# Routed tiles of a mixture of experts: TensorE takes each expert's weights by register, in place of VectorE's copies

## The edit

VectorE no longer copies the weights of either layer; it still copies the bias. TensorE reads the experts of a block of four tiles into registers of its own, at the head of each block, and addresses the weights where they lie, by a register. The two semaphores of the copies and the rings go. The table is moved by one entry, so that both engines read it from their own offset. VectorE's order in a step becomes: the turned rows, then the bias of the same tile.

```diff
-            def take_first(t, k, e):
+            def take_bias(t, k, e):
                 n = k % UNROLL
-                if from_tile(t, k, 2):
-                    dve.wait_ge(r_up, t + (k - 1))
-                v.tensor_copy(w1_now[:, n % 2, :], w1hl[:, bass.ds(e, 1), :]).then_inc(r_first, 1)
                 if from_tile(t, k, UNROLL):
                     dve.wait_ge(r_act, t + (k + 1 - UNROLL))
                 v.tensor_copy(b1_now[:, n, :], p_("b1")[:, bass.ds(e * HC + NS * HC, HC)]).then_inc(r_bias, 1)
-            def take_second(t, k, e):
-                n = k % UNROLL
-                if from_tile(t, k, 2):
-                    dve.wait_ge(r_down, t + (k - 1))
-                v.tensor_copy(w2_now[:, n % 2, :], w2_raw[:, bass.ds(e + NS, 1), :]).then_inc(r_second, 1)
             def routed(t, k, experts):
                 if inside(t, k + 1):
-                    take_first(t, k + 1, experts[k + 2])
                     copy_turned(t, k + 1)
+                    take_bias(t, k + 1, experts[k + 1])
                 if isinstance(t, int) and t + k == 0:
                     shared_base(len(JOBS) - 2)
-                if inside(t, k - 1):
-                    take_second(t, k - 1, experts[k])
...
-            def first_layer(t, k):
+            def first_layer(t, k, e):
                 pe.wait_ge(r_xgT, t + (k + 1))
-                pe.wait_ge(r_first, t + (k + 1))
...
-                    high, low = w1_now[:, n % 2, ch * P:ch * P + P], w1_now[:, n % 2, H + ch * P:H + ch * P + P]
+                    high, low = (w1hl[:, bass.ds(e, 1), half * H + ch * P:half * H + ch * P + P] for half in range(2))
                     mm(o, high, xgT[:, n, 0, :], start=True, stop=False)
                     mm(o, high, xgT[:, n, 1, :], start=False, stop=False)
                     last = mm(o, low, xgT[:, n, 0, :], start=False, stop=True)
...
-            def second_layer(t, k):
+            def second_layer(t, k, e):
                 pe.wait_ge(r_act, t + (k + 1))
-                pe.wait_ge(r_second, t + (k + 1))
...
-                    last = mm(o, hs[:, n, c128], w2_now[:, n % 2, c128], start=ch == 0, stop=ch == HC - 1)
+                    last = mm(o, hs[:, n, c128], w2_raw[:, bass.ds(e + NS, 1), c128], start=ch == 0, stop=ch == HC - 1)
...
+            def experts_from(t):
+                return load(mybir.EngineType.PE, expert_i[0:1, bass.ds(t, UNROLL + 2)], UNROLL + 2, NE - 1)
+
+            pe.wait_ge(tiles_done, 2)
+            pe.wait_ge(wlo_done, NE)
             turn_rows(0, 0)
             shared_back(len(JOBS) - 2)
-            tile_steps(pe, routed)
+            tile_steps(pe, routed, experts_from)
```

More of the change, by code:

```diff
@@ L153, in program @@
         tile_f, tile_i = sb("tile_f", [1, 2, ENTRIES]), sb("tile_i", [1, ENTRIES], I32)
-        expert_i = sb("expert_i", [1, ENTRIES + 2], I32)
+        expert_i = sb("expert_i", [1, ENTRIES + 3], I32)
         end_f, end_i = sb("end_f", [1, NE]), sb("end_i", [1, NE], I32)
@@ L162, in program @@
         yg = pq[:].rearrange("p s k t -> p (s k t)")[:, 0:UNROLL * D].rearrange("p (n d) -> p n d", n=UNROLL)
-        w1_now = gs[:].rearrange("p s k t -> p (s k t)").bitcast(F16).rearrange("p (n h) -> p n h", n=2)
-        w2_now = gd[:].rearrange("p s k t -> p s (k t)")
         b1_now = sb("b1_now", [P, UNROLL, HC])
@@ L209, in program @@
         s_yg = [sem(f"s_yg{n}") for n in range(UNROLL)]
-        r_turned, r_num, r_xgT, r_up, r_act, r_down, r_y, r_row, r_seen, r_first, r_bias, r_second = (
+        r_turned, r_num, r_xgT, r_up, r_act, r_down, r_y, r_row, r_seen, r_bias = (
             sem(n) for n in ("r_turned", "r_num", "r_xgT", "r_up", "r_act", "r_down", "r_y", "r_row", "r_seen",
-                             "r_first", "r_bias", "r_second"))
+                             "r_bias"))
         summed_done = sem("summed_done")
@@ L874, in tiles @@
                 if phase == 0:
-                    v.memset(expert_i[:, 0:ENTRIES + 2:ENTRIES + 1], 0)
+                    v.memset(expert_i[:, 0:2], 0)
+                    v.memset(expert_i[:, ENTRIES + 2:ENTRIES + 3], 0)
                     step(ts(taken[:], tl_sum[:], float(EARLY), None, ALU.min))
                     tt(used[:, 0:NE], taken[:, 1:NE + 1], taken[:, 0:NE], ALU.subtract)
-                v.tensor_copy(expert_i[:, 1 + first:1 + end], tile_f[:, 0, j_all])
+                v.tensor_copy(expert_i[:, 2 + first:2 + end], tile_f[:, 0, j_all])
                 v.tensor_copy(tile_i[:, j_all], tile_f[:, 1, j_all]).then_inc(tiles_done, 1)
@@ L1016, in take_first @@
                 v.tensor_copy(b1_now[:, n, :], p_("b1")[:, bass.ds(e * HC + NS * HC, HC)]).then_inc(r_bias, 1)
-            def take_second(t, k, e):
-                n = k % UNROLL
-                if from_tile(t, k, 2):
-                    dve.wait_ge(r_down, t + (k - 1))
-                v.tensor_copy(w2_now[:, n % 2, :], w2_raw[:, bass.ds(e + NS, 1), :]).then_inc(r_second, 1)
             def routed(t, k, experts):
                 if inside(t, k + 1):
-                    take_first(t, k + 1, experts[k + 2])
                     copy_turned(t, k + 1)
+                    take_bias(t, k + 1, experts[k + 1])
                 if isinstance(t, int) and t + k == 0:
                     shared_base(len(JOBS) - 2)
-                if inside(t, k - 1):
-                    take_second(t, k - 1, experts[k])
             def experts_from(t):
-                return load(mybir.EngineType.DVE, expert_i[0:1, bass.ds(t, UNROLL + 2)], UNROLL + 2, NE - 1)
-            take_first(0, 0, experts_from(0)[1])
+                return load(mybir.EngineType.DVE, expert_i[0:1, bass.ds(t + 2, UNROLL + 1)], UNROLL + 1, NE - 1)
             copy_turned(0, 0)
+            take_bias(0, 0, experts_from(0)[0])
             tile_steps(dve, routed, experts_from)
@@ L1267, in second_layer, with routed @@
                     c128 = slice(ch * P, ch * P + P)
-                    last = mm(o, hs[:, n, c128], w2_now[:, n % 2, c128], start=ch == 0, stop=ch == HC - 1)
+                    last = mm(o, hs[:, n, c128], w2_raw[:, bass.ds(e + NS, 1), c128], start=ch == 0, stop=ch == HC - 1)
                 last.then_inc(r_down, 1)
-            def routed(t, k, _):
+            def routed(t, k, experts):
                 if inside(t, k + 1):
@@ L1275, in routed @@
                 if inside(t, k):
-                    first_layer(t, k)
+                    first_layer(t, k, experts[k + 2])
                 if inside(t, k - 2):
-                    second_layer(t, k - 2)
+                    second_layer(t, k - 2, experts[k])
+            def experts_from(t):
+                return load(mybir.EngineType.PE, expert_i[0:1, bass.ds(t, UNROLL + 2)], UNROLL + 2, NE - 1)
+            pe.wait_ge(tiles_done, 2)
+            pe.wait_ge(wlo_done, NE)
             turn_rows(0, 0)
             shared_back(len(JOBS) - 2)
-            tile_steps(pe, routed)
+            tile_steps(pe, routed, experts_from)
             pe.wait_ge(r_act, TILES)
```

## The program it belongs to

```python
gates = xf @ rW + rb                                  # 2048 x 8
topk_vals, topk_idx = jax.lax.top_k(gates, 2)         # two of eight experts for each token
...
h = _gelu(jnp.einsum('td,edh->eth', xf, W1) + b1[:, None, :])   # 128 -> 512
y = jnp.einsum('eth,ehd->etd', h, W2) + b2[:, None, :]          # 512 -> 128
moe = jnp.einsum('te,etd->td', w, y)                  # w is zero but for the two chosen
```

## Where the time went without the edit

| What | Value |
|---|---|
| median of three runs | 207.28 us (206.44 to 207.54) |
| the profiled execution's own time | 207.59 us |
| span of the profile | 205.7 us |
| busy TensorE matmul, weight load | 168.4 us (82%), 124.4 us (60%) |
| busy VectorE, ScalarE, GpSimd | 142.3 us (69%), 109.9 us (53%), 119.7 us (58%) |
| granted TensorE clock | 0.972 of full speed over the span, 1.00 in the routed tiles |
| VectorE's copy of first-layer weights (L1013), 39 times | 16.5 us, 424 ns each |
| VectorE's copy of second-layer weights (L1022), 39 times | 19.0 us, 486 ns each |

### One profiled run, no edit

The page is one execution under the profiler, slowest core; times in us unless marked ns, Lnnn a source line. Parts: engine busy times, 40 slices in busy tenths (PEclk is TensorE's granted clock), DMA queues, the critical chain, the costliest instruction groups (busy, mean ns, idle before and its releaser), DMA issues.

```text
span 205.7 us, 5098 instructions
## 1 busy us (share of the span) xinstructions
PE 168.4 (82%) x1360; PEld 124.4 (60%) x1360; DVE 142.3 (69%) x602; ACT 109.9 (53%) x297; POOL 119.7 (58%) x166
## 2 busy tenths in 40 slices
PE   0541767759969699997696699999999999989993
PEld 0221555535545335443343599999999999964592
DVE  2999999999896833889643976776676667510073
ACT  2191313454625334477242588888888888864300
POOL 3535458775267883778775047777777777771000
PEclk9999999996999979999699999999999999999998
DMA  6938994001003021011351123222222222000953
GB/s 193 339 135 266 343 396 142 25 27 32 25 5 97 31 79 42 26 52 52 94 131 62 31 65 82 77 77 77 77 71 72 63 67 64 28 20 9 299 193 114
DMA packets 22528, 20.99 MB, mean 102 GB/s; under 512 B 3112, under 2 KB 17756, under 8 KB 22514
## 3 DMA queue, kind: packets, MB, share of 16 engines
q1 hardware_dynamic: 17568, 14.76, 23.7%
q0 software_dynamic: 2272, 4.24, 6.2%
q10 hardware_dynamic: 2674, 1.83, 2.8%
HBM read 13.87 MB, written 6.35 MB: 98 GB/s over the span
## 4 chain that ended last, share of the span: by engine, by line
PE 55%; DVE 31%; issue 5%; POOL 3%; ACT 2%; DMA 1%; DVEq 1%; POOLq 0%
PE psY L1268 9%; PE psG L1268 9%; PE psY L1145 7%; DVE h L804 2%; PE psA L1145 2%; PE psU L1126 2%; DVE xh L798 2%; PE psU L1256 2%; PE psU L1255 2%; PE psU L1254 2%; PE psU L1128 2%; PE psU L1127 2%; DVE pq L776 2%; DVE stats L677 2%; DMA fst<-in_first 1%
## 5 line engine op out<-in xcount | busy, mean ns | idle before, releaser
L487 POOL DMA_INDIRECT expert_results<-pq,to_row x39 | 39.1, 1002 | 21.6 <-issue 11.4
L432 POOL DMA_INDIRECT expert_rows<-rows,pos x32 | 33.4, 1044 | 10.5 <-issue 8.7
L549 ACT ACTIVATE hs<-psU,par 128x512 f32<-128x512 f32 x32 | 21.9, 687 | 24.9 <-PE psU L1128 24.9
L609 ACT ACTIVATE hs<-psU,b_now 128x128 f32<-128x128 f32 x80 | 22.8, 368 | 7.9 <-PE psU L1256 7.7
L1145 PE MATMUL psY<-hs,w_raw 128*128 128x512 f32 x46 | 24.6, 623 | 0.0
L1013 DVE COPY gs<-w1hl 128x1024 f16 x39 | 16.5, 424 | 9.3 <-issue 8.5
L1268 PE MATMUL psY<-gd,hs 128*128 128x128 f32 x160 | 22.2, 281 | 0.0
L1087 PE MATMUL psA<-CTga,gd 128*128 128x128 f32 x64 | 13.0, 366 | 10.6 <-POOL gd L397 8.9
L1268 PE MATMUL psG<-gd,hs 128*128 128x128 f32 x152 | 21.0, 281 | 0.0
L1022 DVE COPY gd<-w_raw 128x512 f32 x39 | 19.0, 486 | 2.0 <-PE psG L1268 1.0
L1268 PEld LDWEIGHTS psY<-gd,hs 128*128 128x128 f32 x160 | 19.4, 192 | 0.0
(11 more groups left out here) (239 smaller groups left out, 449.3 us busy)
## 6 DMA issues: line engine op xcount, KB each, us to landing
w_raw<-in_w SPq DMA_DIRECT2D x20, 256.0 KB, 6.7
xg<-expert_rows SPq DMA_DIRECT2D x39, 65.0 KB, 1.8
mtab<-modulation SPq DMA_DIRECT2D x8, 256.0 KB, 4.6
w_raw<-expert_results SPq DMA_DIRECT2D x8, 256.0 KB, 4.7
x_sb<-in_x SPq DMA_DIRECT2D x4, 256.0 KB, 5.4
rows<-rows SPq DMA_DIRECT2D x8, 128.0 KB, 2.2
out<-w_raw ACTq DMA_DIRECT2D x8, 128.0 KB, 1.9
expert_results<-pq,to_row POOLq DMA_INDIRECT x39
```

What stands on the lines that cost most here:

```text
L432: g.indirect_dma_start(rows_dram, bass.IndirectOffsetOnAxis(ap=pos[:, n:n + 1], axis=0), rows[:, i, k, :], None).then_inc(s_sent[q >= EARL ...
L487: g.indirect_dma_start(back_dram, bass.IndirectOffsetOnAxis(ap=to_row[:, n:n + 1], axis=0), yg[:, n, :], None, bounds_check=T * TOPK - 1, ...
L549: s.activation(hs[:, u % 4, :], sharedU[u % 2][:], ACT.Gelu, bias=p_("b1")[:, r:r + 1], scale=1.0 / WSCALE).then_inc(act_done, 1)
L609: last = s.activation(hs[:, n, ch * P:ch * P + P], routedU[n][:, ch * P:ch * P + P], ACT.Gelu, bias=b1_now[:, n, ch:ch + 1], scale=1.0 / W ...
```

## Timing with the edit

The kernel now needs 10.8% more time.

The changed kernel took 229.55 us (median of four runs, 227.94 to 230.51) against 207.09 us before: the ratio is 1.1079, with a 95% interval of 1.100 to 1.1159, which is 22.3 us more. That is slower, as forecast, but by 2.6 times the 8.7 us that were forecast; it lies inside the wide range.

A forecast was written before the change was run, and what follows sets the result against it. The prediction took TensorE's stream of matmuls to bound the kernel. From 207.3 us it took off 1 for the head and added 4 for table reads and 6 for addresses: about 216 us, range 206.5 to 233.

The forecast's parts named there:

- TensorE's matmuls bound the routed tiles, and VectorE's copies lie beside the path: Steady stretch: TensorE busy all 10.00 us of 10, VectorE 6.82; removing copies frees nothing on the path except at the head.
- About 1 us comes back at the head of the routed tiles: Head of the tiles: TensorE waited 1.1 and 0.7 us for turned rows behind the weight copy; about 1 us returns.
- The table read leaves 0.4 us idle in each of ten blocks: Block heads: TensorE's table read, partly hidden behind the queued second layer, leaves about 0.4 us per block, 4 us.
- An address instruction costs half of the 55 ns between two matmuls: First layer: twelve matmuls 0.33 us longer, half hidden behind the fp32 second layer; 0.15 us over 39 tiles, 6 us.
- The sum adds the read and the addresses: Whole kernel: 207.3 - 1 + 4 + 6, about 216 us, with table read and addresses as separate terms.
- upward case: Routed tiles: an address of 60 ns that nothing hides costs 0.7 us per tile, 28 us in all.
- likeliest one: Whole kernel: about 216 us; the chance of slower by over 0.5% was put at 0.75.
- the gain at the head: Head of the tiles: about 1 us of TensorE's wait for the turned rows comes back.
- the address term: Routed tiles: working out weight addresses adds 0.15 us per tile over 39 tiles, 6 us.

## Afterwards

### Why the prediction got the side right and the size wrong

The main cause of the loss is the work of TensorE's own sequencer: twelve register instructions per tile that work out where an expert's weights lie, together with a read of the expert table into registers for every four tiles. With both kept, the kernel was 22.3 us slower (ratio 1.1079); with the read gone (addresses from the loop's counter instead) and two address instructions per tile left (all matmuls of a layer taking the same columns), it took 206.01 us against 206.34 before (ratio 0.9998, 0.9948 to 1.0048), though the copies were gone and the weights still came by register. The trace of the changed kernel holds this work on TensorE's queue: 468 address instructions, twelve for each of the 39 tiles, of 0.046 us each, and ten reads of 0.82 us (median).

- *TensorE's matmuls bound the routed tiles, and VectorE's copies lie beside the path.* Right. VectorE's busy time fell from 142.3 to 113.3 us with the change and nothing came back: the kernel without the read and with two addresses per tile kept the 1.73 us tile of before.
- *About 1 us comes back at the head of the routed tiles, where TensorE waited for the turned rows behind VectorE's weight copy.* Wrong, by the whole term. Without the copies, and without TensorE's read, TensorE still waited 1.0 and 0.8 us there, against 1.1 and 0.7 before. The chain of waits shows what is left on VectorE: its own reads of the table for the bias (0.80 and 1.17 us of the chain) and the sum of the shared experts (0.76 us), which stand ahead of the rows that TensorE needs. The two reads at the head took 2.73 us in all in place of 1.87, which the prediction did not foresee; why stays open.
- *The table read leaves 0.4 us idle in each of ten blocks, 4 us, the rest hidden behind the queued second layer.* About right for the read alone: put into the kernel before, it cost 2.6 us (ratio 1.0125) and 0.47 us in a block. It does not hold beside the address instructions: on top of those the read lengthened a block by 0.95 us, and the changed kernel's TensorE stood idle for 0.82 us at a head. Less was queued to hide it: with fixed addresses a read starts 1.1 us before the second layer ahead of it ends (132.1 and 133.24 us), in the changed kernel 0.3 us before (149.2 and 149.46 us).
- *An address instruction costs half of the 55 ns between two matmuls, and half of that is hidden behind the fp32 second layer: 0.15 us per tile, 6 us.* This is the step that failed: the price and the hiding. The address instructions alone, in 32 of the 39 tiles, cost 10.6 us (ratio 1.0516). Between nine instructions per tile (the second layer's four matmuls sharing one address) and twelve, a steady tile goes from 1.73 to 1.98 us, so three of them take at least 0.25 us, an estimate of 0.08 us or more for each in place of 0.028 (the instruction itself is recorded at 0.046). The second layer hides them only as long as the sequencer is ahead. With nine per tile it is ahead again after two tiles of a block and the kernel took 214.9 us; with twelve it never is, and each tile waits 0.2 us between its layers.
- *The sum adds the read and the addresses.* It left out that each takes away what hides the other. Apart they cost 2.6 and 10.6 us, 13.2 together, and the change cost 22.3. About 5 us of the rest are the half of the read that is no longer hidden (0.48 us in each of ten blocks), about 2 us the seven tiles that had no address instructions in the run with the addresses alone (10.6 x 7 / 32). Some 2 us are left by these times. Single traces leave less: from the turning of the shared experts' result, just ahead of the routed tiles, to the end of their last second layer 72.3 us pass before, 75.7 with the read alone, 84.5 with the addresses alone and 95.4 with both. So the parts make 3.5 and 12.2 us of 23.1, and the estimates for the other 7.4 us are 4.8 and 2.7 (12.2 x 7 / 32). What bounds how far the sequencer can be ahead was not tested.

The prediction's upward case, an address of 60 ns that nothing hides at 28 us, was nearer to the 22.3 us than its likeliest one. It had no chance of its own, and with 207.3 us before it would have given 235 us, above the upper end of the range, 233 us. That the time fell inside the range, and on the forecast side, does not bear out the sum: of its three terms the gain at the head was not there, and the address term was too small.

The Trainium skill, on the page "Perfetto Trace Analysis", section "Sequencer Loop", says that a sequencer pushes engine instructions into a queue and starts control instructions in its own microcode. The runs agree, if the address instructions are taken to be of the second kind: two per tile cost nothing that the interval separates from zero, twelve cost 10.6 us.

### What to carry to other kernels

Where an engine is full, count what its sequencer has to do as well as what the engine does: a copy on an idle engine that gives the full engine fixed addresses is cheap, and replacing it by register addresses moves the work to the one place that has no room. Price register instructions per tile against the tile's own length, and ask whether the sequencer stays ahead, for up to that point they cost nothing that these runs could tell from zero (two per tile without the read), and past it, here between nine and twelve, they lengthen every tile and take the hiding of other work, the read here, with them. If weights must be addressed by register, look for a way to let many matmuls share one address: with the table read kept and two address instructions per tile in place of twelve, the kernel lost 1% in place of 11%. That kernel gave all matmuls of a layer the same columns, so it shows the price and is no finished way to do it.

### What the runs showed of the hardware

- A weight operand by register is not slow: sixteen per tile with two address instructions ran at the 1.73 us per tile of fixed addresses, and in the changed kernel matmuls that were already queued follow at 0.055 us too (143.98 and 144.04 us).
- An address instruction on TensorE's queue is recorded at 0.046 us, and each costs a starved TensorE an estimated 0.08 us or more (0.25 us for three), longer than the 0.055 us of an fp16 matmul of 128 columns.
- A read of six table entries into registers (0.82 us in the records of the changed kernel, median) lengthens a block by 0.95 us where twelve address instructions per tile keep the sequencer from being ahead, and still by 0.47 us in a kernel whose addresses are fixed, although a second layer of 0.95 us stands just ahead of it.
- In the records a starved matmul looks like any other (0.23 us long in place of 0.22). TensorE's busy time even rose, from 168.4 to 182.6 us; that it starved shows in the distances between starts, in the idle time put down to "issue" and in the register instructions, which the trace lists by line though they count as no busy time.
